# The first rounding pass of a weight quantization moves from VectorE to ScalarE in a fused attention and FFN kernel

### What does this kernel compute?

```python
xn = layernorm(x)                                   # x: [4, 4096, 1024]
# attention: one head of width 1024, rotary table t
q, k, v = xn @ Wq.T + bq, xn @ Wk.T + bk, xn @ Wv.T + bv
q = q * t + rotate_every_two(q) * t                 # k alike
attn = softmax(q @ k.T / sqrt(512)) @ v
# FFN with quantized activations and ternary weights
def qlinear(x, w, b):
    sx = 127 / max(|x|) per row;  xq = clip(round(x * sx), -128, 127)
    sw = 1 / mean(|w|);           wq = clip(round(w * sw), -1, 1)
    return xq @ wq.T / (sx * sw) + b
ffn = qlinear(gelu(qlinear(layernorm(xn) * gamma + beta, w1, b1)), w2, b2)   # hidden 4096
out = x + attn + ffn
```

### What does the change do?

Five edits go together. The first of the three quantization passes (multiply by the scale and add the magic number 12582912) leaves VectorE's `quantize` and becomes `round_piece` on ScalarE: after the exponentials of row i it rounds eight pieces. The two remaining VectorE passes stand at other chunks of a row. The fp8 output gets four buffers instead of two. In the first stage the absolute sums cover 12 pieces in groups 4 to 6, and rows 0 to 5 take 52 pieces, nine a row. The first FFN tile (row 16) is transposed by TensorE into a PSUM bank and copied by VectorE, instead of by DMA.

```diff
-ABS_SLOTS = ((), (), (0, 1, 6, 7, 8, 10), (0, 2, 4, 6, 13, 15), (0, 2, 5, 7), (), (), ())
+ABS_SLOTS = ((), (), (), (), (0, 2, 5, 7), (0, 2, 5, 7), (0, 2, 5, 7), ())
-ABS_STEP = (1, 1, 1, 1, 1, 1, 1, 1)
+ABS_STEP = (1, 1, 1, 1, 1, 1, 1, 2)
...
-                        if g == 5 and s == 0:
-                            e.wait_ge(a_ab, NA)
+                        if g >= 5 and s == 0:
+                            e.wait_ge(a_ab, (2, 8, 12)[g - 5])
...
-            wof = [stg[:, 4608 + i * 256:4608 + (i + 1) * 256].bitcast(F8) for i in range(2)]
+            wofx = [sb(es_b, f"wofx{i}", [128, 1024], F8) for i in range(2)]
+            wof = [stg[:, 4608 + i * 256:4608 + (i + 1) * 256].bitcast(F8) for i in range(2)] + [w[:] for w in wofx]
...
             def quant_chunks(i, c):
                 if not 6 <= i <= 13:
                     return []
-                k0 = 8 * (i - 6) + sum(QUANT_STEP[:c])
-                return list(range(k0, k0 + QUANT_STEP[c]))
+                step = (1, 0, 0, 1, 1, 1, 2, 2) if i > 6 else (0, 0, 0, 2, 1, 1, 2, 2)
+                k0 = 8 * (i - 6) + sum(step[:c])
+                return list(range(k0, k0 + step[c]))
...
-                        if 16 <= i + 2 < 32:
+                        if 17 <= i + 2 < 32:
                             t = i + 2
...
+                            if i == 14 and c == 5:
+                                e.wait_ge(p_cx, 1)
+                                e.wait_ge(p_wev, 28)
+                                dst = OB[1][0].bitcast(BF16)
+                                for j in range(8):
+                                    tr = e.transpose(dst[:, j * 128:(j + 1) * 128], xqb[0][:, j * 128:(j + 1) * 128], identb[:])
+                                tr.then_inc(p_t16, 1)
...
                     def quantize(k):
                         u = 64 - NA + k
-                        e.wait_ge(p_ws[u % 4], 16 * (u // 4 + 1))
-                        e.tensor_scalar(out=wst[u % 4], in0=wst[u % 4], scalar1=stc(SW + (k >= 32)), scalar2=MAGIC32,
-                                        op0=ALU.mult, op1=ALU.add).then_inc(p_q1, 1)
                         e.wait_ge(p_q1, k + 1)
...
-                        if k >= 2:
-                            e.wait_ge(p_sp[k % 2], 16 * (k // 2))
-                        e.tensor_scalar(out=wof[k % 2], in0=wob, scalar1=1.0, scalar2=None,
+                        if k >= 4:
+                            e.wait_ge(p_sp[k % 4], 16 * (k // 4))
+                        e.tensor_scalar(out=wof[k % 4], in0=wob, scalar1=1.0, scalar2=None,
                                         op0=ALU.min, saturate=False).then_inc(p_wq, 1)
...
                                 if c == 7:
+                                    e.wait_ge(p_t16, 1)
+                                    e.wait_ge(p_f, 8 * 14 + 8)
+                                    e.tensor_copy(tin[0][:], OB[1][0].bitcast(BF16)[:]).then_inc(p_x16, 1)
                                     row_centre(17)
...
+                    def round_piece(k):
+                        u = 64 - NA + k
+                        e.wait_ge(p_ws[u % 4], 16 * (u // 4 + 1))
+                        e.activation(out=wst[u % 4], in_=wst[u % 4], func=AF.Identity, scale=stc(SW + (k >= 32)),
+                                     bias=stc(MAGW)).then_inc(p_q1, 1)
+
                     for i in range(32):
                         if i < 16:
...
+                            if i == 6:
+                                e.wait_ge(p_mw, 2)
+                                round_piece(0)
+                            if 6 <= i <= 13:
+                                for k in range(8 * (i - 6) + 1, min(8 * (i - 6) + 9, 64)):
+                                    round_piece(k)
```

More of the change, by code:

```diff
@@ L43 @@
 MAGP = 260
+MAGW = 261
 EB = 262
@@ L62 @@
 NORM_SLOTS = ((8,), (4,), (1, 11), (7,), (2,), (3,), (), ())
-ABS_SLOTS = ((), (), (0, 1, 6, 7, 8, 10), (0, 2, 4, 6, 13, 15), (0, 2, 5, 7), (), (), ())
+ABS_SLOTS = ((), (), (), (), (0, 2, 5, 7), (0, 2, 5, 7), (0, 2, 5, 7), ())
+ABS_BUF = (0, 1, 2, 3, 4, 5, 2, 3, 4, 5, 4, 5)
+ABS_PREV = (None, None, None, None, None, None, 2, 3, 4, 5, 8, 9)
 NA = sum(len(v) for v in ABS_SLOTS)
-ABS_STEP = (1, 1, 1, 1, 1, 1, 1, 1)
+ABS_STEP = (1, 1, 1, 1, 1, 1, 1, 2)
 QUANT_STEP = (1, 1, 0, 1, 1, 1, 1, 2)
@@ L141, in stage_w @@
             def stage_w(u):
-                return big0[:, 20480 + (u % 6) * 2048:20480 + (u % 6 + 1) * 2048].bitcast(F32)
+                return big0[:, 20480 + ABS_BUF[u] * 2048:20480 + (ABS_BUF[u] + 1) * 2048].bitcast(F32)
             wq = big1[:, 24576:32768]
@@ L265, in _ @@
                             load_tab(g + 1, b)
-                            if 2 <= g <= 3:
-                                load_x(16 + 4 * g + b)
+                            if g == 3:
+                                load_x(28 + b)
+                        if g == 2:
+                            for j in range(4):
+                                load_x(24 + j)
                 @blk.gpsimd
@@ L279, in load_piece @@
                     def load_piece(u):
[L280 to L284, removed]
+                        if ABS_PREV[u] is not None:
+                            e.wait_ge(a_ab, ABS_PREV[u] + 1)
+                        e.dma_start(out=stage_w(u), in_=wsrc(u)).then_inc(a_ws[ABS_BUF[u]], 16)
+                    for g in range(4):
                         for s in range(banks(g)):
-                            u = abs_piece(g, s)
-                            if u is not None and u + 6 < NA:
-                                load_piece(u + 6)
                             if g < 4 and s >= 9 and s % 2 == 1:
@@ L293, in _, with load_wv @@
                                             in_=qst_v[:, :, b * 256:(b + 1) * 256]).then_inc(a_qsp[b], 16)
-                                if g == 1 and b < 3:
+                                if g == 3 and b < 3:
                                     load_piece(2 * b)
                                     load_piece(2 * b + 1)
-                    for j in range(4):
+                    def load_wv(j):
                         e.wait_ge(a_xn, applied(24 + j))
@@ L304, in _ @@
                         e.dma_start(out=tin[i][:], in_=q_d[i]).then_inc(a_tin[i], 16)
+                    load_piece(6)
+                    load_wv(0)
+                    load_piece(7)
+                    load_piece(8)
+                    load_wv(1)
+                    load_piece(9)
+                    load_piece(10)
+                    load_wv(2)
+                    load_piece(11)
+                    load_wv(3)
                     e.wait_ge(a_tin[0], 16)
@@ L490, in _ @@
                             if u is not None:
-                                e.wait_ge(a_ws[u % 6], 16 * (u // 6 + 1))
+                                e.wait_ge(a_ws[ABS_BUF[u]], 16 * (ABS_BUF[:u].count(ABS_BUF[u]) + 1))
                                 e.activation(out=stage_w(u), in_=stage_w(u), func=AF.Abs,
@@ L507, in build_nc @@
             stg = sb(es_b, "stg", [128, 5120], F32)
-            onesf = sb(es_b, "onesf", [128, 128], F32)
+            onesf = stg[:, 4608:4736]
             mx8 = sb(es_b, "mx8", [128, 8], F32)
@@ L540, in build_nc @@
             p_wq = sem("p_w_quantized")
-            p_sp = [sem(f"p_w_spilled{i}") for i in range(2)]
+            p_sp = [sem(f"p_w_spilled{i}") for i in range(4)]
             p_w1 = [sem(f"p_w1_loaded{i}") for i in range(8)]
@@ L561, in build_nc @@
             p_wev = sem("p_wv_bank_evicted")
+            p_t16 = sem("p_first_ffn_row_transposed")
+            p_x16 = sem("p_first_ffn_tile_copied")
             p_od = sem("p_ffn_out_made")
@@ L579, in abs_chunks @@
                     return []
-                k0 = NA + 8 * i + sum(ABS_STEP[:c])
+                k0 = NA + 9 * i + sum(ABS_STEP[:c])
                 return [k for k in range(k0, k0 + ABS_STEP[c]) if k < 64]
@@ L656, in _ @@
                         stage(u)
+                    e.memset(stc(MAGW), MAGIC32)
                     e.memset(stc(MAGP), MAGIC).then_inc(p_mag, 1)
-                    e.memset(onesf[:], 1.0).then_inc(p_one, 1)
+                    e.memset(onesf, 1.0).then_inc(p_one, 1)
                     for k in range(NA, 64):
@@ L678, in _ @@
                         e.wait_ge(p_wq, k + 1)
-                        e.dma_start(out=wdst(k), in_=wof[k % 2]).then_inc(p_sp[k % 2], 16)
+                        e.dma_start(out=wdst(k), in_=wof[k % 4]).then_inc(p_sp[k % 4], 16)
                     def load_w1(c):
@@ L698, in next_row @@
                         load_row(f)
-                    e.wait_ge(p_sp[0], 16 * 16)
-                    e.wait_ge(p_sp[1], 16 * 16)
+                    for b in range(4):
+                        e.wait_ge(p_sp[b], 16 * 8)
                     for c in range(4):
@@ L712, in _ @@
                     next_row(3)
-                    e.wait_ge(p_sp[0], 16 * 32)
-                    e.wait_ge(p_sp[1], 16 * 32)
+                    for b in range(4):
```

(19 more changed lines are left out.)

### What did one profiled run look like?

How to read it: one execution, slowest core, us unless ns; L and a number is a source line. 1 busy time by engine, 2 the same in 40 slices (tenths; PEclk the granted TensorE clock), 3 DMA queues, 4 the chain that set the end, 5 groups by cost and what they waited for, 6 DMA issues and landing times.

```text
span 1192.5 us, 18394 instructions; the slowest of 8 cores (1180.4 to 1192.5 us)
## 1 busy us (share of the span) xinstructions
PE 1141.8 (96%) x5506; PEld 525.3 (44%) x5506; DVE 701.0 (59%) x1390; ACT 436.1 (37%) x733; POOL 244.9 (21%) x315
## 2 busy tenths in 40 slices
PE   4999899999999999999899897999999999999998
PEld 2444444444444444444344343444444444444443
DVE  4576564444444487776776744656566656666553
ACT  2237353343333312112222233444444554444432
POOL 3322120111110123232222262211111122211000
PEclk9999999999999999999999998999999999999999
DMA  9969782596778879999999898844434433344443
GB/s 286 329 199 319 238 191 81 154 265 176 204 215 217 214 201 240 249 235 212 231 209 217 219 249 185 201 107 112 110 98 98 100 105 98 104 105 89 87 92 110
DMA packets 210018, 213.10 MB, mean 179 GB/s; under 512 B 163840, under 2 KB 163840, under 8 KB 209920
## 3 DMA queue, kind: packets, MB, share of 16 engines
q1 hardware_dynamic: 180288, 109.66, 38.1%
q0 software_dynamic: 29632, 102.25, 31.2%
HBM read 146.84 MB, written 29.36 MB: 148 GB/s over the span
## 4 chain that ended last, share of the span: by engine, by line
PE 64%; DMA 9%; DVE 4%; issue 3%; POOL 1%; ACT 0%; DVEq 0%; SPq 0%; POOLq 0%; ACTq 0%
PE pb L738 30%; PE pb L757 30%; DMA w1q_sp<-stg 4%; DMA w2q_sp<-stg 4%; PE pb L783 3%; DMA tin<-stg 2%; DVE fb L852 1%; DVE stg L922 1%; DVE stg L927 1%; POOL stg L653 0%; PE pb L777 0%; DVE stg L932 0%; DVE xr L959 0%; DVE stg L842 0%; DVE obT L996 0%
## 5 line engine op out<-in xcount | busy, mean ns | idle before, releaser
L738 PE MATMUL pb<-big,tin 128*128 128x512 bf16 (+1 forms) x2048 | 470.9, 381 | 9.9 <-DMA tin<-stg 8.7
L757 PE MATMUL pb<-big,pt 128*128 128x512 bf16 (+1 forms) x2048 | 467.0, 379 | 0.0
L738 PEld LDWEIGHTS pb<-big,tin 128*128 128x128 bf16 x2048 | 200.6, 98 | 251.4 <-issue 16.8
L757 PEld LDWEIGHTS pb<-big,pt 128*128 128x128 bf16 x2048 | 200.4, 98 | 241.7
L1041 ACT ACTIVATE pr<-fb,st 128x512 bf16<-128x512 f32 x128 | 90.9, 713 | 267.9 <-DVE st L860 267.9
L875 DVE SCALAR_TENSOR_TENSOR fb<-pb,st,big 128x512 f32<-128x512 f32 x128 | 95.6, 747 | 146.4 <-PE pb L738 110.5
L852 DVE TENSOR_SCALAR_CACHE_REDUCE fb<-pb 128x512 f32<-128x512 f32 x128 | 87.0, 687 | 105.1 <-PE pb L738 97.7
L1062 ACT ACTIVATE fb<-fb 128x512 f32<-128x512 f32 x128 | 80.4, 628 | 185.8 <-DVE fb L875 185.5
L653 POOL DMA_DIRECT2D stg<-w_c x112 | 61.4, 550 | 350.8 <-DVE stg L927 133.9
L325 PE MATMUL pb<-xnT,wk 128*128 128x512 bf16 x512 | 115.6, 384 | 3.6 <-ACT xnT L465 3.6
L1057 ACT ACTIVATE pr<-fb,st 128x512 f16<-128x512 f32 x128 | 94.9, 804 | 28.4 <-DVE st L897 28.4
(11 more groups left out here) (84 smaller groups left out, 689.3 us busy)
## 6 DMA issues: line engine op xcount, KB each, us to landing
stg<-w_c POOLq DMA_DIRECT2D x112, 512.0 KB, 5.9
wv<-x_keys SPq DMA_DIRECT2D x16, 512.0 KB, 8.5
tab<-rope_c SPq DMA_DIRECT2D x32, 256.0 KB, 9.3
x<-x_keys SPq DMA_DIRECT2D x16, 512.0 KB, 15.0
big<-w_c POOLq DMA_DIRECT2D x16, 512.0 KB, 16.9
xr<-x_keys SPq DMA_DIRECT2D x16, 512.0 KB, 7.4
partial<-xr SPq DMA_DIRECT2D x16, 512.0 KB, 5.9
stg<-x_keys POOLq DMA_DIRECT2D x16, 512.0 KB, 5.0
```

What stands on the lines that cost most here:

```text
L738: mm = e.matmul(FB[k % 4][:], tin[t % 2][:, j * 128:(j + 1) * 128], (big0[:, c * 4096 + j * 512:c * 4096 + (j + 1) * 512] if t < 16 else w ...
L757: return e.matmul(bank[h][:], pt[:, c * 512 + s * 128:c * 512 + (s + 1) * 128], (big1[:, c * 4096 + s * 1024 + h * 512:c * 4096 + s * 1024 ...
```

### How long did it take before?

| what | value |
|---|---|
| time, median of 3 runs | 1196.42 us (1194.95 to 1199.99) |
| profiled execution: its own time | 1194.07 us |
| its span (slowest core, core 5) | 1192.5 us (cores: 1180.4 to 1192.5) |
| TensorE (PE) busy | 1141.8 us (96%) |
| VectorE (DVE) busy | 701.0 us (59%) |
| ScalarE (ACT) busy | 436.1 us (37%) |
| first quantization pass, line 922, VectorE | 64 x 752 ns, 48.1 us |
| ScalarE pass scale-and-shift over 128 x 1024 fp32, line 1076 | 1231 ns each |
| load of a weight piece (stg<-w_c), issue to landing | median 5.9 us |
| DMA transposes pt<-pr between 440 and 690 us, issue to landing | median 7.2 us |

### What was predicted before the run?

TensorE was taken to bound the kernel, busy for 1141.8 of 1192.5 us, so only its gaps and the slow stretches behind them could be won. Terms 9 + 14.7 - 8 + 1, about 17 us, gave 1179 us, range 1168 to 1197.

### Faster or slower?

Faster: a run takes 1.6% less time than it did.

| what | before | after |
|---|---|---|
| time, median of 6 runs | 1195.68 us | 1178.61 us |
| ratio after / before | | 0.9838, 95% interval 0.98 to 0.9877 |
| profiled execution: its own time | 1194.07 us | 1174.06 us |
| its span, slowest core | 1192.5 us (core 5) | 1172.5 us (core 3) |
| first stage, up to the loop's first product; mean of 8 cores | 214.4 us | 210.7 us |

Two of the six executions of the changed kernel (1225.53 and 1330.57 us) were slow ones, with one half of the cores at a lower granted clock, and the ratio is taken without them. The stretches are read from the timelines: rows by the start of the transposes of the attention output, which stand behind the first chunk of each row's second product on TensorE. On the mean core the loop's other stretches agree within 0.2 us.

The account below looks back on a forecast made before the run.

Parts of the forecast that it names:

- The total, 1179 us: Whole kernel: forecast time 1179 us, range 1168 to 1197, about 17 us gained; faster 0.74, same 0.13, slower 0.13.
- 9 + 6.7 + 1: Forecast gains: 9 us at the switch, 14.7 less 8 us in the quantization rows, 1 us in the first stage.
- the 14.7 us: Quantization rows: TensorE's 10.1 us waiting for obT plus 3.2 + 1.4 us of low clock, all expected back.
- 1 us a row: Quantization rows: first exponential about 644 instead of 639.95, chunk near 652, needed at 651.92; 8 us charged in all.
- 9 of the 11.7 us at the switch: Switch to the FFN: 8.7 us wait for tin plus 3.0 us of low clock; 9 us expected back.
- The first stage may gain 1 us: First stage: a possible gain of 1 us, added to the sum.
- The way to slower: Eight rows: loads 5 us later than median stop TensorE, 1.5 us low clock each; 52 us against 25 won, 1223 us.

### Why was the prediction right, and which of its steps were not?

The main cause of the gain is not the leading part of the change. The kernel became 1.6% faster by three other things, and the largest by its stretch is the four output buffers for the rounded pieces in place of two. With them and all three passes on VectorE the eight quantization rows (rows 6 to 14) took 252.2 us, their length without any wait of TensorE, in all eight cores on two chips, against 261.4 us on the mean core before; the changed kernel with two buffers took 258.8 us there. Put alone into the kernel before, four buffers gave 252.2 us in four of the eight cores of the profiled execution, and 261.4 to 271.3 us in the other four, where loads of weight pieces came late; over five executions they made the mean core 6.0 us shorter. The second thing is the first FFN tile transposed by TensorE instead of DMA: 41.4 us for the switch without it, 34.7 with it. The third is the rearranged first stage: it ended at 213.3 us as before and at 208.8 us rearranged, on one chip; whether fewer sums, their later place or the later loads made it was not separated. Moving the first rounding pass to ScalarE earned nothing that the time shows: with that pass put back on VectorE and all else kept, the kernel took 0.9835 of the time of before (0.9793 to 0.9877), the changed kernel 0.9837 (0.9811 to 0.9864) on the same chip, and with the pass on VectorE the mean core was 2.6 us shorter.

- **The total, 1179 us.** Measured 1178.61 us. Sum and direction were right, and on the mean core the terms came out as 7.2 + 6.5 + 3.7 us where 9 + 6.7 + 1 were forecast. That the sum came within 1 us is luck: its terms were off in both directions, and by the ratio of 0.9838 the gain is 19.4 us, not 17.
- **"VectorE loses 48 us of first passes, and four output buffers relax the spill waits, so the 14.7 us should go."** The weak step: two edits were put down as one cause. VectorE was not late because it had too much to do but because it stood in line behind its own spills (the transfers that write the rounded pieces out), 31.6 us of waits in 25 places in the slowest core. With four buffers those waits are gone, and VectorE can keep all three passes, busy for 202.53 of 260 us, without TensorE waiting once. With the pass on ScalarE and two buffers the spill waits stay (40.8 us in one core) and the rows take 258.8 us, only 2.6 us less than before. A small slip beside it: of the 10.1 us that TensorE waited for obT, the copy of the transposed attention output, 9.8 lie in these rows, in three waits and not four.
- **"ScalarE rounds eight pieces ahead of the next exponentials; the slack is used up; 1 us a row."** The mechanism is there as described: the last rounding waits 4.51 us for its load, ends right before the first exponential, and the chunk reaches TensorE 1.19 us late. Its size was too high. The changed kernel's rows are 0.6 to 2.7 us longer than the 252.2 us with the pass on VectorE, in three profiled executions, not 8. In most rows the last chunks still came in time: in the profiled execution of the result TensorE waited for score chunks 0 to 5 times per core between 420 and 690 us, 2.0 us on the mean core.
- **The two errors cancelled.** The 14.7 us were read from the slowest core, whose rows lost 267.2 - 252.2 = 15.0 us; the mean core lost 9.2. Gain and charge were both about 6 us too large for the mean core, so the forecast of 6.7 us met the measured 6.5 by luck.
- **"9 of the 11.7 us at the switch, because the score transposes of row 15 use the same crowded queue."** Right in kind: the tile no longer makes TensorE wait, and in its place TensorE waited 4.9 us for the first score chunk of row 15, with a granted clock of 0.91 around it, in the slowest core. The mean core won 7.2 us, the slowest 3.9.
- **"The first stage may gain 1 us."** The most undersized term: 3.7 us. The table waits on VectorE (11.0 us) and a 4.3 us wait of TensorE for the transposed rows were in the trace of before and were not priced. With the first-stage sums put back where they were, waits of 10.7 and 3.9 us at the same two places come back in one core.
- **The way to slower,** late loads that stop TensorE in every row: not seen in the changed kernel. In its slowest core three waits for score chunks came to 2.7 us in those rows, where 5 us in each of eight rows had been put down. Late loads did stop TensorE with four buffers alone in the kernel before: in one core VectorE's first pass waited 11.7 us for pieces, and TensorE 12.2 us for score chunks.

A word on the spills: 128 KB took 5.9 to 6.7 us at the median from issue to landing in these rows of the kernel before, at a DMA share of 0.93, and a buffer is free again only then. At two buffers and about 31.5 us for eight pieces, 3.9 us each, a buffer came round every 7.9 us, hardly longer than its spill and the pass that fills it. The Trainium skill, page "DMA: Bandwidth & Descriptors", section "Anatomy of one DMA", puts about 2 us of fixed time on a transfer, most of it the confirmation that the last byte has landed; by its formula 128 KB would take 2.3 us, an estimate. The trace has more than twice that under load, and the trace decides.

### What carries over to other kernels?

Before an engine is relieved of work, look at what it waits for: VectorE stood in order behind its own output transfers, and two more output buffers freed it where taking a third of its passes away did not (252.2 against 258.8 us). When a change bundles several edits, price each by a stretch of its own, with the mean of the cores beside the slowest one, because the slowest core's excess belongs to one stretch of one execution. An engine that idles for 63% of the span, as ScalarE did before, is not a free place for work that has to wait for loads, if work that others wait for stands behind it in the same order: here the move cost 0.6 to 2.7 us in the rows.

### What did the runs show of the hardware that was not expected?

In the slowest core of the changed kernel the DMA transposes of score chunks that were issued between 440 and 660 us landed in 6.1 us at the median and 9.0 at most. Of those issued between 664 and 700 us the median was 14.4 us and the longest 19.5; the first one of row 15, on which TensorE waits, took 16.3 us (693.97 to 710.27). In the same stretch the 512 KB and 256 KB loads of the FFN weights and biases go out, and they took 8 to 18 us themselves; that they hold up the transposes was not tested. After TensorE's wait of 4.9 us its next eight matmuls took 3.28 us instead of 1.89, and the granted clock of the 20 us around it was 0.91. In the kernel with four buffers and VectorE's three passes, TensorE ran 260 us at a granted clock of 1.00 with VectorE 78% busy and a DMA share of 0.97: neither figure held TensorE up.
